# A four-layer graph network on one core: the first layer of its second part in per-edge scalars, and a node pass with three buffer slots

**Trace summary.** The page is one execution under the profiler, slowest core; times in us unless marked ns, Lnnn a source line. Parts: engine busy times, 40 slices in busy tenths (PEclk is TensorE's granted clock), DMA queues, the critical chain, the costliest instruction groups (busy, mean ns, idle before and its releaser), DMA issues. The chain is left out here.

```text
span 10374.8 us, 167210 instructions
## 1 busy us (share of the span) xinstructions
PE 7168.4 (69%) x38141; PEld 5047.2 (49%) x38141; DVE 6560.6 (63%) x22596; ACT 1465.4 (14%) x3077; POOL 6878.1 (66%) x6908
## 2 busy tenths in 40 slices
PE   4656877887777977778877779777784576650091
PEld 2436644585444754445754448544464365650071
DVE  5676366677666776666776667766668675540177
ACT  0124000031000030000310001300004312440005
POOL 4765377747777747777477777477776676757666
PEclk8755566799666997667996669976677687875555
DMA  3145488638787366776387883678854323651107
GB/s 137 44 149 183 80 98 99 83 83 99 98 99 99 57 108 100 97 100 78 87 98 99 100 100 52 114 99 98 100 73 150 111 68 115 177 144 28 23 27 304
DMA packets 565579, 1052.35 MB, mean 101 GB/s; under 512 B 190045, under 2 KB 271022, under 8 KB 565288
## 3 DMA queue, kind: packets, MB, share of 16 engines
q0 software_dynamic: 204800, 382.27, 39.1%
q1 hardware_dynamic: 237544, 512.94, 13.4%
q10 hardware_dynamic: 123072, 155.41, 4.8%
HBM read 552.56 MB, written 509.93 MB: 102 GB/s over the span
## 5 line engine op out<-in xcount | busy, mean ns | idle before, releaser
L963 POOL DMA_INDIRECT G<-tab,gidx x4800 | 4573.7, 953 | 2307.4 <-issue 1461.2
L1150 PE MATMUL PS<-G,lring 128*1 128x128 f32 x9600 | 1926.6, 332 | 1100.4 <-DMA G<-tab,gidx 1047.7
L1165 PE MATMUL PS<-G,M 128*128 128x128 f32 x9600 | 2473.6, 379 | 161.3 <-DVE G L394 92.4
L396 DVE SCALAR_TENSOR_TENSOR G<-G,whole,PS 1x128 f32<-1x128 f32 (+1 forms) x3900 | 1304.2, 334 | 1539.4 <-PE PS L1150 950.0
L1165 PEld LDWEIGHTS PS<-G,M 128*128 128x128 f32 x9600 | 1829.1, 242 | 797.7 <-DVE G L396 374.9
L1150 PEld LDWEIGHTS PS<-G,lring 128*1 128x1 f32 x9600 | 642.2, 89 | 2139.1 <-DMA G<-tab,gidx 1726.1
L417 DVE TENSOR_SCALAR M<-keyrow,keycol,wccol 128x128 f32 (+1 forms) x4804 | 1358.7, 359 | 28.0 <-issue 7.0
L1119 ACT COPY big<-PS 128x512 f32 x250 | 146.3, 585 | 5227.2 <-PE PS L1161 5227.2
L1110 DVE TENSOR_TENSOR Y<-PS,big 128x512 f32<-128x512 f32 x950 | 657.1, 692 | 343.8 <-PE PS L1165 326.1
L745 ACT ACTIVATE big<-big,nb,rs 128x128 f32<-128x128 f32 x1564 | 615.1, 480 | 452.9 <-POOL nb L736 382.1
L396 DVE SCALAR_TENSOR_TENSOR carry<-G,whole,PS 1x128 f32<-1x128 f32 (+1 forms) x1300 | 434.6, 334 | 165.0
(11 more groups left out here) (422 smaller groups left out, 10524.5 us busy)
## 6 DMA issues: line engine op xcount, KB each, us to landing
tab<-Y SPq DMA_DIRECT2D x1200, 256.0 KB, 3.8
G<-tab,gidx POOLq DMA_INDIRECT x4800, 4.8
big<-agg SPq DMA_DIRECT2D x90, 832.0 KB, 8.1
x<-big ACTq DMA_DIRECT2D x60, 832.0 KB, 4.2
big<-x SPq DMA_DIRECT2D x60, 832.0 KB, 5.4
xt_d<-big ACTq DMA_DIRECT2D x30, 858.0 KB, 7.5
x2n<-big ACTq DMA_DIRECT2D x30, 838.5 KB, 3.5
big<-x2n SPq DMA_DIRECT2D x30, 838.5 KB, 5.4
```

The costliest lines, as they stand in the source:

```text
L396: nc.vector.scalar_tensor_tensor(carried if jj == GR else row0(j), row0(j - 1), whole[0:1, bass.ds(tile + jj - 1, 1)], local(jj - 1), ALU. ...
L963: pool.indirect_dma_start(G[:, t % RG, 0:D], None, tab_in(k), bass.IndirectOffsetOnAxis(ap=gidx[:, t:t + 1], axis=0)).then_inc(l_got[t % R ...
L1150: nc.tensor.matmul(PS[0:1, CAR, j, :], lring[:, GR * h + j:GR * h + j + 1], G[:, s, 0:D], start=True, stop=True).then_inc(l_row, 1)
L1165: ins = nc.tensor.matmul(PS[:, SUM + h, j, :], M[:, GR * h + j, :], G[:, s, 0:D], start=True, stop=True)
```

**Starting point.**

- time, median of 3: 10388.33 us (10387.66 to 10405.26)
- profiled execution: 10376.99 us, its span 10374.8 us
- PE, DVE, POOL, ACT busy, share of the span: 69%, 63%, 66%, 14%
- mean granted TensorE clock: 0.727 of full speed
- first start of L1006 (start of inner layer 0): 980.0 us
- first start of L963 (round 1 of layer 0): 1184.8 us
- first start of L1063 (start of inner layer 1): 2257.2 us
- combined pass, L1769 from and to: 8704.8 to 9284.2 us

**Computes.**

```python
batch0 = zeros(50000)
x = layernorm(x + L0(x, src, dst, edge_weight))
x = layernorm(x + L1(x, ..., edge_weight, batch0, edge_index))
x = layernorm(x + L2(x, edge_attr_128, src, dst, ...))
x = layernorm(x + L3(x, edge_index, ...))

def L1(x, W, b, gamma, beta, edge_weight, seg_ids, edge_index):
    h = segment_mean(x, seg_ids)          # one row, since all ids are 0
    def prop(z): return segment_sum(edge_weight[:, None] * z[src], dst)
    for i in range(5):
        z = h @ W[i] + b[i]
        x_start = prop(z)
        xi = h
        for _ in range(5):
            xi = (prop(xi) + x_start) / (2.0 + GAMA)
        out = gamma[i] * (xi - mean(xi)) / sqrt(var(xi) + BN_EPS) + beta[i]
        h = where(out > 0, out, LEAKY_SLOPE * out)
    return h[seg_ids]
# L2: conv = agg @ W * norm_dst + b, sfeat = (nfeat @ W + b) / (in_deg + 1), plus edge sums
# L3: xt = x @ W.T + bias, attention over incoming edges, weighted segment sum
```

**Patch.** Two parts. In inner layer 0 the four full rounds and the start in closed form are replaced by four rounds on two scalars per edge position: the values of the second half of the tiles (100) are gathered by GpSimd from a small table of pairs in DRAM, those of the first half are picked on the chip, two tiles at a time, by a one-hot product on TensorE (two products of 400 columns) and a masked sum on VectorE (a product and a reduction of 800 elements each). The segment sums are made by scans over transposed tiles, with a carry over the tiles. Behind the rounds the feature rows of all positions are expanded from three scalars each by a product with three rows (50 products of 512 columns) and copied by ScalarE; layer 0's sums for the normalisation come from sums over scalars. In the combined pass each area has three slots, SyncE stores as well as loads, ScalarE alternates the copies of one chunk with the scalings of the chunk before, VectorE writes its sum over the loaded area and takes statistics group by group, and GpSimd adds two chunks ahead of its scalings. The other layers and passes keep their work.

```diff
+        pair_d = dram("pair_d", (T * P, 2))
+        hi_d = dram("hi_d", (TG, P), U8)
...
-            return l * NL + k - 1
+            return (l - 1) * NL + k
...
-        def start_pe(pe):
...
+        def scalars_sp(sp):
+
+            for k, row in enumerate((0, 2)):
+                sp.dma_start(SAD[:, k, :, :], coef_d[row, :].rearrange("(g t i) -> t g i", g=2, i=P)).then_inc(o_ld, 16)
+            sp.wait_ge(o_ab, 1)
+            table = pair_d.rearrange("(g t i) k -> t g (i k)", g=2, i=P)
+            rows_ab = AB.rearrange("p g i k -> p g (i k)")
+            sp.dma_start(table, rows_ab).then_inc(o_st, 16)
+            sp.wait_ge(o_h8, 1)
+            sp.dma_start(hi_d, HI8).then_inc(o_hr, 16)
+            sp.wait_ge(o_hr, 16)
+            sp.dma_start(HIR, hi_d.rearrange("t i -> (t i)").partition_broadcast(P)).then_inc(o_hr, 16)
+            for r in range(1, SR):
+                sp.wait_ge(o_ab, r + 1)
+                sp.dma_start(table, rows_ab).then_inc(o_st, 16)
+            sp.wait_ge(o_co, 1)
+            for k, v in enumerate((A5, SAD[:, 0, :, :], SAD[:, 1, :, :])):
+                sp.dma_start(coef_d[k, :].rearrange("(g t i) -> t g i", g=2, i=P), v).then_inc(o_cs, 16)
+            sp.wait_ge(o_cs, 48)
+            for g in range(T // GR):
+                q = g % NG
+                if g >= NG:
+                    sp.wait_ge(o_ex, g - NG + 1)
+                sp.dma_start(Y[0:3, GR * q:GR * q + GR, :], coef_d[0:3, GR * g * P:GR * (g + 1) * P]
+                             .rearrange("k (s f) -> k s f", f=P)).then_inc(o_cf[q], 16)
...
+        def scalars_pool(pool):
+
+            pool.wait_ge(o_idx, 1)
+            for r in range(SR):
+                pool.wait_ge(o_st, 16 * (r + 1))
+                for t in range(TG, T):
+                    pool.indirect_dma_start(GS[:, t, :], None, pair_d, bass.IndirectOffsetOnAxis(
+                        ap=G2[:, t:t + 1], axis=0)).then_inc(o_got, 16)
...
+            nc.vector.tensor_tensor(LOH, iota_f[:, 0:T].unsqueeze(1).to_broadcast([P, TG, T]),
+                                    LOF[:, 0:TG].unsqueeze(2).to_broadcast([P, TG, T]), ALU.is_equal)
...
+            for c in range(OHQ):
+                nc.vector.tensor_scalar(OH[:, w * c:w * c + w, :].rearrange("p t e -> p (t e)"),
+                                        HIR[:, w * P * c:w * P * (c + 1)], part_f[:, 0:1], None,
+                                        ALU.is_equal).then_inc(o_oh, 1)
...
+            def picked(r, n):
+                dve.wait_ge(o_pg, HALF * r + n + 1)
+                b = (HALF * r + n) % 3
+                if HALF * r + n >= 3:
+                    dve.wait_ge(o_rd, HALF * r + n - 2)
+                nc.vector.tensor_tensor(
+                    SELP[b], bank2(n % 2).rearrange("p j (k n) -> p j k n", k=2),
+                    LOH[:, 2 * n:2 * n + 2, :].unsqueeze(2).to_broadcast([P, 2, 2, T]), ALU.mult).then_inc(o_tt, 1)
+
+            def added(r, n):
+                dve.wait_ge(o_tt, HALF * r + n + 1)
+                nc.vector.tensor_reduce(GS[:, 2 * n:2 * n + 2, :], SELP[(HALF * r + n) % 3], AX.X, ALU.add).then_inc(o_rd, 1)
+
+            for r in range(SR):
+                for n in range(HALF):
+                    picked(r, n)
+                    if n:
+                        added(r, n - 1)
+                added(r, HALF - 1)
+                for g in range(2):
+                    ts = slice(TG * g, TG * g + TG)
+                    if g:
+                        dve.wait_ge(o_got, 16 * TG * (r + 1))
+                    else:
+                        link(dve, "dve", nc.vector.memset(col[:, 7:8], 0.0))
+                    nc.vector.tensor_tensor(WV[:, :, ts], GS[:, ts, :].rearrange("p t k -> p k t"),
+                                            wccol[:, ts].unsqueeze(1).to_broadcast([P, 2, TG]),
+                                            ALU.mult).then_inc(o_v, 1)
+                dve.wait_ge(o_vt, r + 1)
+                for k in range(2):
+                    for g in range(2):
+                        ins = nc.vector.tensor_tensor_scan(AB[:, g, e, k], KPS[:, g, e], PS[0:TG, 4, 2 * k + g, e],
+                                                           0.0, ALU.mult, ALU.add)
+                link(dve, "dve", ins)
+                nc.vector.tensor_copy(tail[:, 0:2, :], AB[:, :, TE, :].rearrange("p g k -> p k g")).then_inc(o_tl, 1)
+                dve.wait_ge(o_cr, 2 * r + 2)
+                for k in range(2):
+                    ins = nc.vector.tensor_tensor_scan(run[:, k, 1:T + 1], tile_keep, bank(5)[0:1, T * k:T * k + T],
+                                                       0.0, ALU.mult, ALU.add)
+                ins.then_inc(o_tl, 1)
+                dve.wait_ge(o_cr, 2 * r + 3)
+                link(dve, "dve", nc.vector.tensor_copy(cin1.rearrange("p k g -> p (k g)"), PS[0:TG, 6, 0, 0:4]))
+                for k in range(2):
+                    for g in range(2):
+                        ins = nc.vector.scalar_tensor_tensor(AB[:, g, e, k], KP[:, g, e], cin1[:, k, g:g + 1],
+                                                             AB[:, g, e, k], ALU.mult, ALU.add)
+                ins.then_inc(o_ab, 1)
+                dve.wait_ge(o_ab, r + 2)
+                for k in range(2):
+                    nc.vector.tensor_tensor(SAD[:, k, :, e], SAD[:, k, :, e], AB[:, :, e, k], ALU.add)
+                if r < SR - 1:
+                    dve.wait_ge(o_tb, r + 2)
+                    nc.vector.tensor_copy(CT.rearrange("p (s t) -> p s t", s=4), PS[:, 7, :, 0:TG]).then_inc(o_ct, 1)
...
+            for r in range(SR):
+                pe.wait_ge(o_ct, r + 1)
+                for n in range(HALF):
+                    pe.wait_ge(o_oh, (2 * n + 1) * OHQ // TG + 1)
+                    if HALF * r + n >= 2:
+                        pe.wait_ge(o_tt, HALF * r + n - 1)
+                    for j in range(2):
+                        ins = nc.tensor.matmul(bank2(n % 2)[:, j, :], OH[:, 2 * n + j, :], CT, start=True, stop=True)
+                    ins.then_inc(o_pg, 1)
...
+            for g in range(T // GR):
+                q = g % NG
+                pe.wait_ge(o_cf[q], 16 * (g // NG) + 16)
+                if g >= NG:
+                    pe.wait_ge(l_xc, g - NG + 1)
+                nc.tensor.matmul(bank(q), rows4[0:3, 0:D], Y[0:3, GR * q:GR * q + GR, :].rearrange("p s f -> p (s f)"),
+                                 start=True, stop=True).then_inc(o_ex, 1)
+
+        def scalars_act(act):
+            for g in range(T // GR):
+                act.wait_ge(o_ex, g + 1)
+                nc.scalar.copy(zt_of(g // NG, g % NG), PS[:, g % NG, :, :]).then_inc(l_xc, 1)
...
-        X2L, YL, VC, X3, O3 = areas([D + 1, D, D, D, DX])
-        at = 2 * NJ * (4 * D + 1 + DX)
+        X2L, YL, X3, O3 = areas([D + 1, D, D, DX], slots=SLOTS)
+        at = SLOTS * NJ * (3 * D + 1 + DX)
...
+                def store(c, s, n, later):
+                    np_, nj = size(c)
+                    sp.wait_ge(d_x3[s], n + 1)
+                    sp.dma_start(chunk(x3, c, D), X3[s][0:np_, 0:nj, :]).then_inc(d_sx[s], 16)
+                    if later:
+                        load(*later)
+                    sp.wait_ge(d_o[s], n + 1)
+                    sp.dma_start(chunk(xt_d, c, D + HEADS), O3[s][0:np_, 0:nj, 0:D + HEADS]).then_inc(d_so[s], 16)
+                    sp.dma_start(chunk(ad_d, c, HEADS), O3[s][0:np_, 0:nj, D + HEADS:DX]).then_inc(d_so[s], 16)
+                turns = CHUNKS // SLOTS
+                for u in range(SLOTS):
+                    load(u, u, 0)
+                with sp.Fori(0, turns - 1) as i:
+                    for u in range(SLOTS):
+                        store(SLOTS * i + u, u, i, (SLOTS * i + SLOTS + u, u, i + 1))
+                for u in range(SLOTS):
+                    store(CHUNKS - SLOTS + u, u, turns - 1, (None, 0, turns) if u == 0 else None)
+                store(None, 0, turns, None)
...
-                lagged(pool, add, scale)
+                add(0, 0, 0)
+                add(1, 1, 0)
+                with pool.Fori(0, CHUNKS // SLOTS - 1) as i:
+                    for u in range(SLOTS):
+                        scale(SLOTS * i + u, u, i)
+                        add(SLOTS * i + u + 2, (u + 2) % SLOTS, i + (u + 2) // SLOTS)
+                m = CHUNKS // SLOTS - 1
+                scale(CHUNKS - 3, 0, m)
+                add(CHUNKS - 1, 2, m)
+                scale(CHUNKS - 2, 1, m)
+                add(None, 0, m + 1)
+                scale(CHUNKS - 1, 2, m)
+                scale(None, 0, m + 1)
...
+                def spread(c, s, q, js):
+                    np_, nj = size(c)
+                    dve.wait_ge(d_v1, before_chunk(c, QA) + q + 1)
+                    for j in js:
+                        ins = nc.vector.bn_stats(st6[0:np_, j, :], YL[s][0:np_, j, :])
+                    return ins
...
-                lagged(dve, rows, transformed)
+                one_ahead(dve, rows, transformed)
...
```

(151 more changed lines are left out.)

175 lines of the change are left out of this document (119 added, 56 removed).

**Outcome.** Faster: a run takes 5.9% less time than it did.

The changed kernel takes 9775.46 us (median of 8 runs, 9760.4 to 9793.25) where the kernel before takes 10387.99 us (8 runs, 10372.85 to 10405.26): 612.5 us less, ratio 0.941, 95% interval 0.9399 to 0.9421. The prediction was 9740 us, between 9630 and 9880.

What follows compares the result with a forecast made beforehand. GpSimd's gathers were taken to bound layer 0's rounds, and GpSimd's work with ScalarE's serial row the combined pass. From 10388 us, 560 for layer 0 and 90 for the pass came off: 9738 us, expected 9740, between 9630 and 9880.

Steps and rivals of the forecast that it cites:

- The main cause: Inner layer 0, scalar rounds for full rounds: from 1276 us to about 715 us, 560 less.
- GpSimd's row of gathers bounds a scalar round: Layer 0 rounds: 100 gathers take GpSimd 125 us, or 167 at 1.67 us each; VectorE 95, TensorE 70 to 140 us.
- The terms of layer 0: Inner layer 0: some 15 us ahead, four rounds of 150 us, 100 us behind them; about 715 us.
- the serial tail: End of each layer 0 round: transposes, scans, carry and store of the pairs, in series, put at 20 us.
- What stands ahead of the first gather: Start of inner layer 0, before the four scalar rounds: put at some 15 us.
- The expansion and the sums: Behind layer 0's rounds: 50 products of 512 columns at 1.8 us each, plus sums, 100 us.
- the step that failed: Combined pass: three slots put loads ahead, a chunk falls from 19 to 16 us, 90 us less for 30 chunks.
- its way to the other side: Picks without overlap (235 us a round), 30 us tail, SyncE stores delaying loads 7 us a chunk: about 10,400 us; slower 0.01.

**Why the prediction was right, and where its sum was off.**

**The main cause, right and shown.** The kernel became 612.5 us faster because inner layer 0 no longer moves 128-feature rows: four rounds of 200 row gathers and their start gave way to four rounds of 100 gathers of 8-byte pairs and one expansion. Layer 0 fell from 1277 to 692 us in the profiles, 585 us: the four rounds from 1072 to 584 us, what stands ahead of and behind them from 205 to 108. With the scalar rounds put in alone and the old combined pass kept, a chip on which the kernel before takes 10252.66 us gave 9671.16 us, 581.5 us less.

**GpSimd's row of gathers bounds a scalar round: right, and shown.** The prediction took 1.25 us a gather, 125 us a round, and put TensorE and VectorE beside it. In the profile one gather follows another at 1.25 us, VectorE's two operations for two tiles come every 1.8 us (1.9 were estimated), and VectorE waits 36.9 us for the last pairs. With 80 instead of 100 gathers, the picks on TensorE and VectorE as before, layer 0 became 104 us shorter, 1.3 us for each gather left out. VectorE still waited 11.6 us in such a round. Had the picks been the bound, the same cut would have given nearly nothing. TensorE was busy 83 us of a round at a granted clock of 0.83, within the 70 to 140 us of the prediction.

**The terms of layer 0: a little too large.** Rounds were put at 150 us and come 141.4 us apart (1138.92 to 1563.07 us for three): the serial tail with the store of the pairs, put at 20 us, costs GpSimd 13 us, and a gap within the round nearly 4. What stands ahead of the first gather is 7 us, not 15. The expansion and the sums, put at 100 us, take 101 (the last update of the pairs ends at 1571 us, the first product of layer 1 starts at 1672 us). One cost wasn't in the sum: the first round's gathers last 21 us longer, 20 of them in one gather beside a long VectorE operation (below). Together 692 us instead of 715.

**The combined pass: the step that failed.** The prediction said that a third slot puts the loads ahead, so that GpSimd's work and ScalarE's row leave 16 us a chunk and the pass falls by 90 us. It fell by 27 us on the first chip, to 18.4 us a chunk, and by 63 us on another. The sum had no term for what the transfers do once those of several chunks overlap; that stores on SyncE's one queue hold back the loads by 7 us a chunk stood only in its way to the other side. The load of agg, the second of a chunk's two loads, did land 6.8 us later (13.8 instead of 7.0), and in spite of the third slot GpSimd waited 4.6 us a chunk for it where it had waited 4.0. The DMA share of 0.65 before the change looks like room, but it belonged to a pass in which transfers alternated with waits: after it the share was 0.99 at no more than 189 GB/s. The cause is the short pieces: the attention scalars of a chunk are stored in 1664 pieces of 16 bytes. With one in thirteen of them stored the same pass took 429 us instead of 512 on one chip, GpSimd was busy 191 of 200 us, its wait for the load was gone, and the rate was 246 GB/s on the same single queue. The Trainium skill, in "DMA: Bandwidth & Descriptors", Specifications, names 512 bytes as the least transfer for the full rate and says that shorter ones are read, changed and written back. The direction agrees with that cut; the mechanism itself no run here shows.

**How much of this is the one queue that the pieces share with the loads is open.** With the three stores issued by ScalarE's queue again and three slots kept, the pass took 500 us where it took 512 on the same chip. That is not the price of the shared queue: the DMA share fell from 0.99 to 0.83, but ScalarE now stood 4.0 us a chunk to wait for the stores and issue them, so the 12 us are a gain less this cost. On the one queue SyncE stood 5.3 us (median) to issue the store of the attention scalars, 0.9 us with the pieces cut. No run had the pieces on a queue whose engine has nothing else to do.

**Why the pieces hadn't been seen before.** In the kernel before, the same cut changed 10245.51 us to 10239.55 us, ratio 0.9996 with an interval of 0.9986 to 1.0006. There a chunk was a chain, in which a load was issued only when VectorE had done with its slot, and the stores had another queue than the loads. The pieces cost time only after both had changed; which of the two hid them was not isolated.

**What stays open.** Between the chips the new pass differs by 40 us (553 against 512 and 513), while the old pass differs by 6 (579.5, 573.1 and, with the pieces cut, 575.5). The first chip does move transfers more slowly: a gather of 512-byte rows lands there after 4.8 and 5.3 us (medians before and after the change), in the six profiles on the other two after 3.4 to 3.6. That this is what costs the pass 40 us fits, but it wasn't isolated. The 30 us by which inner layers 1 to 4 were longer in the profile after were 8 us on another chip, and no run looked for their cause.

**What to carry to other kernels.**

Size a gain in a pass by every resource that the freed chain will then load: take the transfers of one chunk by piece size and by queue as well as by bytes, since a DMA share measured while the pass waits elsewhere says little about the room in it. Where the rows of a graph layer are combinations of a few fixed rows, carry the coefficients through the rounds and expand once. When two engines share such rounds by tiles, move tiles until neither waits: here 36.9 us of VectorE's wait in a round were left (such a split was not run).

**What the runs showed of the hardware.**

Beside a single VectorE operation one of GpSimd's gathers lasted as long as that operation. The timeline of the start of layer 0 after the change (start us, us, engine, operation, idle before it):

```profile
987.24 0.97 POOL L1066 DMA_INDIRECT Y<-pair_d,G  x1 [21.28 <-DVE G L1086]
987.57 20.98 DVE L1091 TENSOR_TENSOR big<-iota_f,G 128x20000 bf16<-128x20000 f32 x1
988.50 0.34 SPq L1045 DMA_DIRECT2D big<-hi_d  x1
988.52 20.85 POOL L1066 DMA_INDIRECT Y<-pair_d,G  x1 [0.30 <-issue]
...
1009.67 0.95 POOL L1066 DMA_INDIRECT Y<-pair_d,G  x1 [0.30 <-issue]
...
1011.24 7.27 DVE L1103 TENSOR_SCALAR big<-big,part_f 128x3200 f32<-128x3200 uint8 x4
...
1013.55 3.29 POOL L1066 DMA_INDIRECT Y<-pair_d,G  x1 [0.30 <-issue]
```

The second gather takes 20.85 us instead of 0.95 and ends 0.8 us, not quite one gather, after the 20.98 us comparison of two on-chip operands; during the four uint8 comparisons a gather takes up to 3.29 us. Beside the picks, whose product reads PSUM and one on-chip operand, gathers keep their 0.95 us (timeline of 1150 to 1175 us). The same 20.85 us stand in all five other profiles with scalar rounds. The Trainium skill, in "SBUF — State Buffer", Who interferes with whom, calls the ports that VectorE and GpSimd share an exclusive lock, and says that a VectorE instruction with two SBUF inputs contends with a GpSimd instruction that reads SBUF. By that rule the gather, whose offsets lie in SBUF, waits and the picks' product does not disturb it, and the trace agrees with both. The same section tells of a probe in which `tensor_tensor` did not hold up DMAs; the gather here was held up. No run here took the operation away.

The issue of a store can itself stand in a crowded queue. The store of 26 KB in 1664 pieces kept SyncE 8.1 us (median) on the first chip and 5.3 and 5.4 us on two others where stores and loads shared its queue, 0.9 us with 128 pieces (2 KB), and ScalarE 0.9 to 1.1 us where the stores had its queue to themselves.

The bound of the combined pass depended on the chip: 553 us on one, 512 and 513 us on two others, for the same code.
